# Three differences of q, computed on VectorE in place of GpSimd

## The edit

`q_diff` moves word for word from GpSimd to VectorE. Its first part (one subtraction, r = q minus its bf16 part) stands behind the two normalises of the first half, ahead of `q_max`. Its second part (two subtractions, whose results are bf16) stands behind `recip0` (in the steps before 0, behind `weight0` too), ahead of the normalises of the second half. GpSimd no longer does any of the three.

```diff
@@ -754,16 +754,6 @@
                         pool.wait_ge(a_max, 2 * (T // 2 + 1))
                     nc.gpsimd.tensor_tensor(a_row[:], a_row[:], a_part[:, n - 1], ALU.subtract).then_inc(a_step, 1)
 
-            def q_diff(T, s, step):
-                q, m, r = (qf[:, n, :] for n in range(3))
-                if step == 0:
-                    pool.wait_ge(q_casts, Q_CASTS * T + 1)
-                    nc.gpsimd.tensor_tensor(r, q, q_out[:, s, 2, :], ALU.subtract).then_inc(q_diffs, 1)
-                else:
-                    pool.wait_ge(q_casts, Q_CASTS * T + 4)
-                    nc.gpsimd.tensor_tensor(q_out[:, s, 1, :], m, q_out[:, s, 0, :], ALU.subtract).then_inc(q_diffs, 1)
-                    nc.gpsimd.tensor_tensor(q_out[:, s, 4, :], r, q_out[:, s, 3, :], ALU.subtract).then_inc(q_diffs, 1)
-
             def weight0(T, s):
                 a3 = arg0[:, s].rearrange("p (g f) -> p g f", f=F)
                 pool.wait_ge(recip0_done, T + 1)
@@ -778,12 +768,8 @@
                     products0(t + 5, 1 - s)
                 if live(t):
                     build_v(t, s)
-                if live(t + 2):
-                    q_diff(t + 2, s, 0)
                 if s == 1 and live(t + 3):
                     a_rows(t + 3, 2)
-                if live(t + 2):
-                    q_diff(t + 2, s, 1)
                 if live(t + 4) and not starts(t):
                     weight0(t + 4, s)
                 if s == 0 and live(t + 4):
@@ -874,6 +860,16 @@
                 dve.wait_ge(misc_used, MISC * T + 5)
                 v.tensor_tensor(qf[:, 0, :], psM[:, 0:J], w(4, G), ALU.mult).then_inc(q_steps, 1)
 
+            def q_diff(T, s, step):
+                q, m, r = (qf[:, n, :] for n in range(3))
+                if step == 0:
+                    dve.wait_ge(q_casts, Q_CASTS * T + 1)
+                    v.tensor_tensor(r, q, q_out[:, s, 2, :], ALU.subtract).then_inc(q_diffs, 1)
+                else:
+                    dve.wait_ge(q_casts, Q_CASTS * T + 4)
+                    v.tensor_tensor(q_out[:, s, 1, :], m, q_out[:, s, 0, :], ALU.subtract).then_inc(q_diffs, 1)
+                    v.tensor_tensor(q_out[:, s, 4, :], r, q_out[:, s, 3, :], ALU.subtract).then_inc(q_diffs, 1)
+
             def q_max(T):
 
                 q, m = qf[:, 0, :], qf[:, 1, :]
@@ -926,6 +922,8 @@
                     normalise(t - 1, 0, 0, 2 * (1 - s))
                     normalise(t - 1, 0, 1, 2 * (1 - s))
                 if live(t + 2):
+                    q_diff(t + 2, s, 0)
+                if live(t + 2):
                     q_max(t + 2)
                 if live(t + 5):
                     max0(t + 5, 1 - s)
@@ -938,6 +936,8 @@
                     recip0(t + 4)
                 if starts(t) and live(t + 4):
                     weight0(t + 4, s)
+                if live(t + 2):
+                    q_diff(t + 2, s, 1)
                 if exp_first(t) and t >= -3:
                     q_product(t + 3)
                     args0(t + 5, 1 - s)
```

## The computation

```python
def _cin(inputs, params):
    res, outs = inputs, []
    for wq, wk, wv, cw in params:
        x0_wk, x0_wv, xi_wq = inputs * wk, inputs * wv, res * wq
        phi = jnp.einsum('bfk,bgk->bkfg', x0_wk, xi_wq)
        alpha = jax.nn.softmax(phi, axis=2)                     # over f
        x = alpha * jnp.transpose(x0_wv, (0, 2, 1))[:, :, :, None]
        out = jnp.einsum('bkc,cj->bjk', x.reshape(Bb, Kk, -1), cw[0])
        outs.append(out)
        res = out
    return jnp.concatenate(outs, axis=1).sum(axis=-1)
```

## Baseline

| what | value |
|---|---|
| time, median of 3 (lowest, highest) | 2539.87 us (2539.6, 2540.49) |
| the profiled execution: its own time, its span | 2538.8 us, 2537.0 us |
| mean granted TensorE clock | 0.998 of full |
| TensorE busy | 2489.6 us, 98% |
| VectorE busy | 2050.1 us, 81% |
| ScalarE busy | 1788.9 us, 71% |
| GpSimd busy | 2077.1 us, 82% |
| in the chain that ended last | TensorE 96%, VectorE 2%, SyncE 1% |
| idle of GpSimd before L764, for ScalarE's cast L651 | 147.1 us in 128 times |
| idle of VectorE before L887, for TensorE's sums L391 | 206.2 us in 125 times |

### One profiled run, no edit

How to read it: one execution, slowest core, us unless ns; L and a number is a source line. 1 busy time by engine, 2 the same in 40 slices (tenths; PEclk the granted TensorE clock), 3 DMA queues, 4 the chain that set the end, 5 groups by cost and what they waited for, 6 DMA issues and landing times.

```text
span 2537.0 us, 105619 instructions
## 1 busy us (share of the span) xinstructions
PE 2489.6 (98%) x35456; PEld 2040.0 (80%) x35456; DVE 2050.1 (81%) x2459; ACT 1788.9 (71%) x4223; POOL 2077.1 (82%) x1721
## 2 busy tenths in 40 slices
PE   5999999999999999999999999999999999999899
PEld 4788888888888888888888888888888888888599
DVE  7888888888888888888888888888888888888710
ACT  3777777777777777777777777777777777777522
POOL 3998989899898989889898989889898889888100
PEclk9999999999999999999999999999999999999999
DMA  4422222222222222222222222222222222223395
GB/s 149 122 60 62 54 66 54 62 60 59 61 58 64 52 63 59 60 60 60 62 54 66 54 60 60 61 61 58 62 54 66 54 62 60 59 61 100 70 232 106
DMA packets 420895, 178.20 MB, mean 70 GB/s; under 512 B 343152, under 2 KB 419952, under 8 KB 420080
## 3 DMA queue, kind: packets, MB, share of 16 engines
q1 hardware_dynamic: 420848, 177.55, 30.6%
HBM read 96.59 MB, written 80.77 MB: 70 GB/s over the span
## 4 chain that ended last, share of the span: by engine, by line
PE 96%; DVE 2%; SPq 1%; ACT 0%; DMA 0%; POOL 0%; issue 0%; DVEq 0%; POOLq 0%
PE psM L451 23%; PE psA L373 20%; PE psS L391 18%; PE psZ L422 13%; PE psB L405 6%; PE psZ L443 4%; PE psZ L427 3%; PE psM L443 3%; PE psM L477 2%; PE psA L477 1%; PE psS L462 1%; PE psA L492 1%; SPq L318 0%; DMA arg<-z_dram 0%; ACT E L612 0%
## 5 line engine op out<-in xcount | busy, mean ns | idle before, releaser
L612 ACT ACTIVATE E<-psA 128x400 f32<-128x400 f32 x2560 | 1173.2, 516 | 378.5 <-PE psA L373 378.1
L903 DVE TENSOR_TENSOR E<-E,psB 128x2000 f32<-128x2000 f32 x512 | 1119.4, 2228 | 105.7 <-PE psB L405 103.7
L451 PE MATMUL psM<-cw_sb,y0T 124*128 124x200 f32 (+1 forms) x3328 | 740.8, 343 | 0.0
L373 PE MATMUL psA<-q_st,a_diag 128*128 128x200 bf16 x5120 | 688.2, 253 | 6.1 <-ACT E L612 3.8
L373 PEld LDWEIGHTS psA<-q_st,a_diag 128*128 128x128 bf16 x5120 | 494.9, 120 | 151.7 <-issue 85.1
L451 PEld LDWEIGHTS psM<-cw_sb,y0T 124*128 124x128 f32 (+1 forms) x3328 | 532.3, 191 | 14.5
L391 PE MATMUL psS<-E,ones_f 128*32 128x200 f32 x10240 | 484.1, 334 | 0.8 <-ACT E L612 0.8
L772 POOL TENSOR_TENSOR arg<-arg,s 128x1600 f32<-128x1600 f32 x124 | 451.9, 3645 | 9.7
L770 POOL TENSOR_TENSOR arg<-arg,rec 128x1600 f32<-128x1600 f32 x124 | 357.4, 2882 | 69.8 <-DVE rec L849 69.8
L422 PE MATMUL psZ<-E,v_st 128*32 128x200 f32 x8192 | 393.6, 333 | 0.3 <-DVE E L903 0.3
L391 PEld LDWEIGHTS psS<-E,ones_f 128*32 128x32 f32 x10240 | 308.5, 110 | 100.9 <-ACT E L612 1.0
(11 more groups left out here) (58 smaller groups left out, 2477.7 us busy)
## 6 DMA issues: line engine op xcount, KB each, us to landing
q_st<-q_parts SPq DMA_DIRECT2D x256, 200.0 KB, 3.6
a_diag<-a_parts SPq DMA_DIRECT2D x2048, 3.8 KB
q_parts<-q_out SPq DMA_DIRECT2D x128, 250.0 KB, 2.0
E<-z_dram SPq DMA_DIRECT2D x64, 250.0 KB, 9.4
q_parts<-q_out SPq DMA_DIRECT2D x128, 100.0 KB, 2.0
z_dram<-zS SPq DMA_DIRECT2D x512, 25.0 KB, 1.5
out<-ks SPq DMA_DIRECT2D x512, 0.8 KB
z_dram<-zS SPq DMA_DIRECT2D x512, 12.5 KB, 1.4
```

What stands on the lines that cost most here:

```text
L373: mm = nc.tensor.matmul(psA[:, bank, j * G:(j + 1) * G], a_diag[:, s, u, :, fa], q_st[:, s, u, :], start=True, stop=True)
L451: mm = nc.tensor.matmul(psM[:, 0:J], y0T[0:n, c, :], cw0_sb[0:n, c, :], start=i == 0, stop=i == NCH0 - 1)
L612: nc.scalar.activation(E[:, e, c // 2, (c % 2) * 2 * G:(c % 2 + 1) * 2 * G], psA[:, ARG_BANK[c], 0:2 * G], ACT.Exp).then_inc(exp_done, 1)
L903: v.tensor_tensor(x, x, psB[:, :, p * G:(p + 1) * G].unsqueeze(1).to_broadcast((P, FA, 2, G)), ALU.mult).then_inc(norm_done, 1)
```

## Forecast, written ahead of the run

The prediction took TensorE to bound the kernel where the change acts. The loop gains 0 and loses 0, the warm-up costs about 1 us: 2540 + 1 = 2541 us, 8 in 10 between 2537 and 2740.

## On the chip

Change in run time: +6.4%.

The changed kernel takes 2700.83 us (median; 2699.87 to 2701.61) against 2539.73 us before: 1.0636 times as long, 95% interval 1.0623 to 1.0649. It is 161 us slower. The profiled execution spans 2699.8 us, TensorE's mean granted clock is 0.997 (0.998 before).

What follows compares the result with a forecast made beforehand.

Steps and rivals of the forecast that it cites:

- the range that was given: Whole kernel: 8 in 10 between 2537 and 2740 us.
- the time that was called likeliest: Whole kernel: 2541 us, with chance 0.50 of staying within 0.2% of the time before.
- TensorE bounds the loop and what leaves GpSimd buys nothing: In the loop: TensorE is busy for all of a 400 us stretch, so work taken from GpSimd gains 0.
- Three differences add 1.1 us a tile to VectorE, which its slack holds: VectorE, each 18.4 us tile: about 0.37 us per difference; normalises end 1.1 us later, still before TensorE's L422; loop loses 0.
- the 0.6 forecast: Second half's normalises: would end at 1213.9, 0.6 us before TensorE first needs them in L422 at 1214.50.
- The store of q slips by about 1.3 us, which SyncE's 2 us of free time cover: In the loop: q's store comes about 1.3 us later, within SyncE's 2 us free before its next loads; costs 0.
- The warm-up costs about 1 us: Warm-up: last two differences fall behind layer-0 weights, delaying first stores of q 2 to 4 us, mostly hidden: about 1 us.
- The first of the two last differences starts ahead of GpSimd's product: Behind the reciprocal L849: the first difference can start before GpSimd's L770, which starts 0.09 us after L849's end.
- The second may follow without a gap, so the likeliest time is 2541 us: Behind the first of the two last differences: the second waits for nothing, may follow directly; called close to even; 2541 us.
- The likeliest case: The second difference gets in before GpSimd's L770: 2541 us; chance within 0.2% 0.50, against slower 0.44.
- If the product slips in, the second waits about 2.9 us, a tile takes 19.7 us, and the kernel 2705 us: Rival: L770 runs between the two differences by mutual exclusion; 124 tiles cost about 165 us; chance of slower 0.44.

## Looking back

### Why the time rose by 161 us, and where the prediction was right and wrong

The main cause: GpSimd's product of layer 0's weights with the reciprocal (2.88 us, released by the reciprocal that stands right ahead of the two last differences) takes the turn between these two differences, and the second is held until it ends. It takes 3.04 us instead of 0.36 in every tile of the loop. The normalises behind it come late, TensorE waits for them, and a tile takes 19.73 us instead of 18.43: 1.3 us in each of 124 tiles. With both differences in one instruction the kernel took 2539.6 us, with both ahead of the reciprocal 2540.5 us, and with the same work cut into two other pieces behind the reciprocal 2700.1 us. The measured time lies within the range that was given, but 160 us from the time that was called likeliest.

- *TensorE bounds the loop and what leaves GpSimd buys nothing.* Right for the kernel before. With the first difference alone on VectorE the time stayed at 2538.8 us, and with all three there and the two last in one instruction at 2539.6 us, though GpSimd's busy time fell from 2077 to 1903 us.
- *Three differences add 1.1 us a tile to VectorE, which its slack holds.* Right in its conclusion as long as none is held, and too high: in the kernel with the two last differences in one instruction VectorE's idle time before the reciprocal of the sums fell from 206 to 149 us, 0.46 us a tile, and the normalises ended 1.2 us ahead of TensorE's need instead of the 0.6 forecast. VectorE's whole busy time rose by 80 us there, 0.62 us a tile: the one instruction took 0.51 us for two differences, records of instructions that wait for nothing overlap by up to 0.1 us at their ends, and a small operation of layer 0 shortly behind `q_max` (L834 before) fell from 0.45 to 0.31 us on average. Before the change, in the loop, that operation took 0.59 us and ended 0.04 us behind GpSimd's first difference (1205.59 and 1205.55), which is no longer there.
- *The store of q slips by about 1.3 us, which SyncE's 2 us of free time cover.* Right in its conclusion: with the two last differences in one instruction the pause between that store and the loads behind it fell from 2.1 to 1.4 us in one tile, and TensorE waited for no load of q.
- *The warm-up costs about 1 us.* TensorE's first product with the normalised weights (L422) began at 81.16 us before, at 82.09 with the two last differences in one instruction, and at 83.92 in the changed kernel, where the last difference was held for 3.04 us in the warm-up too. So 0.9 us for the order, which the time did not show clear of the noise (2539.6 us), and about 1.8 us more in the changed kernel, which the held difference probably explains.
- *The first of the two last differences starts ahead of GpSimd's product.* Right: it began at 1211.31, the product at 1211.48.
- *The second may follow without a gap, so the likeliest time is 2541 us.* This is the step that failed. VectorE's instructions do follow without a gap, but that does not keep the turn: where the two were cut into 300 and 100 elements, GpSimd demonstrably waited for the first piece (its product grew by 0.1 us) and still went ahead of the second, which took 2.87 us. The likeliest case was the wrong one of two that were held to be near even.
- *If the product slips in, the second waits about 2.9 us, a tile takes 19.7 us, and the kernel 2705 us.* The mechanism is the one that happened: the difference took 3.04 us, 2.7 us more than its own 0.36. That the total met 19.73 us and 2700.8 us so closely is in part luck, as two errors cancel. The forecast added 1.1 + 2.9 = 4.0 us to a VectorE that was busy for 15.7 us a tile, and left it no idle time. VectorE's busy time grew by only 2.9 us, to 18.6 (377.45 of 400 us, times 19.73), and 1.1 us of idle time stayed, 0.8 of it the wait for TensorE's product that the first half's normalises read. The loss is smaller than the 2.9 us because VectorE had idled 1.66 us for TensorE's sums; that idle time went first, and 1.3 us were left.

The Trainium skill, "SBUF — State Buffer", section "Who interferes with whom", states that a VectorE instruction with two inputs in SBUF contends with a GpSimd instruction that reads SBUF, and, for the modes in which VectorE uses both ports, that whoever issues first holds the pair for its whole instruction while the other fully blocks. The differences are of the first kind, with two inputs in SBUF. The traces agree that they contend with GpSimd's product, and show a hold for the whole instruction with them too, both ways: the difference held for about 2.7 us behind the product, and the product held for 0.2 us (3.09 instead of 2.88) behind the one instruction that does both differences. The length of the hold follows the GpSimd instruction: with the product cut into pieces, the first of 2.21 us, the difference fell from 3.04 to 2.37 us, both 0.67 us less.

### What to carry to other kernels

Before a VectorE operation with two inputs in SBUF is placed, look at what GpSimd starts in that moment; here the price was not set by the operation's own 0.36 us but by the GpSimd operation that came first (2.88 us long, 2.7 us of it waited out). A signal that releases a long GpSimd operation belongs behind such VectorE operations, or they belong in one instruction: each boundary between two of them is a place where GpSimd can enter. Work moved away from an engine that does not set the end bought nothing here even without a collision (2538.8 to 2540.5 us against 2539.7), and with one it cost 161 us.

### What the runs showed of the hardware that was not expected

- Two VectorE instructions back to back, which depend on nothing, do not keep GpSimd out: with 300 and 100 elements the second took 2.87 us, while all 400 in one instruction took 0.51 us.
- It goes the same way for GpSimd: with its product in two pieces of 2.21 and 0.98 us, the waiting difference ran after the first piece and took 2.37 us instead of 3.04.
- In the changed kernel the product starts 0.13 us before the difference ahead of it ends and is still not longer (2.88 us). With the piece of 300 elements ahead of it the product starts 0.25 us before that piece ends and is 0.1 us longer, and with all 400 in one instruction 0.35 us before and 0.2 us longer. So the last 0.1 us or so of a VectorE record seems to hold nobody up; this is inferred from the lengths, not tried by itself.
